# A four-layer graph network kernel: the value bias behind the second normalisation, and the head of the step in another order

**Profiler page.** One profiled execution on the slowest core, in us unless ns is written; L12 is line 12 of the kernel. 1 busy time (PEld: TensorE's weight loads), 2 busy tenths in 40 slices (PEclk: granted clock), 3 DMA queues, 4 the chain that ended last, 5 costly groups with the idle time before them and its releaser, 6 DMA issues.

```text
span 900.5 us, 25357 instructions
## 1 busy us (share of the span) xinstructions
PE 826.4 (92%) x10841; PEld 680.3 (76%) x10856; DVE 729.1 (81%) x1651; ACT 613.1 (68%) x732; POOL 298.4 (33%) x311
## 2 busy tenths in 40 slices
PE   5987999989999999999999899999999899983884
PEld 3665689857997589856998579975898579962883
DVE  3437787888979887888978898798879899786984
ACT  2564576777859685787758777687857768565641
POOL 2022432326314342325413262234323164134501
PEclk9998999999999999999999999999999999996897
DMA  9905116470378315491375603792274902930100
GB/s 181 151 25 93 49 52 111 74 169 1 96 97 143 93 48 95 74 164 47 95 97 100 136 2 104 87 168 67 71 97 79 169 14 71 126 65 25 58 18 23
DMA packets 166464, 77.40 MB, mean 86 GB/s; under 512 B 136624, under 2 KB 154160, under 8 KB 166352
## 3 DMA queue, kind: packets, MB, share of 16 engines
q1 hardware_dynamic: 156864, 58.48, 33.9%
q0 software_dynamic: 8448, 16.78, 10.6%
q10 hardware_dynamic: 1040, 0.52, 0.2%
HBM read 54.66 MB, written 4.33 MB: 66 GB/s over the span
## 4 chain that ended last, share of the span: by engine, by line
PE 68%; DVE 19%; ACT 5%; issue 4%; POOL 1%; POOLq 0%; DVEq 0%; ACTq 0%
PE ring L1299 18%; PE Z L1267 12%; PE ring L1245 12%; PE ring L1280 9%; PE Z L1316 6%; PE ring L1243 3%; DVE x L882 2%; PE ring L1181 2%; PE ring L1197 2%; DVE x L966 2%; DVE meanvar L875 2%; PE ring L1210 2%; DVE cmat L846 2%; DVE x L979 2%; DVE x L971 1%
## 5 line engine op out<-in xcount | busy, mean ns | idle before, releaser
L664 ACT ACTIVATE steps<-sjrow,steepsi 128x1024 bf16<-128x1024 f32 x248 | 266.4, 1138 | 96.5 <-DVE cmat L846 74.5
L846 DVE TENSOR_TENSOR cmat<-steps,adj 128x1024 f16<-128x1024 bf16 x180 | 153.8, 900 | 34.7 <-PE ring L1299 21.7
L1299 PE MATMUL ring<-vparts,cmat 128*128 128x66 bf16 x4416 | 146.6, 195 | 18.3 <-DVE vparts L994 7.7
L1299 PEld LDWEIGHTS ring<-vparts,cmat 128*128 128x128 f16 x4416 | 143.8, 98 | 19.9 <-issue 9.6
L1267 PEld LDWEIGHTS Z<-vv,probs 128*128 128x128 f32 x1024 | 123.1, 192 | 21.4 <-issue 17.2
L1245 PE MATMUL ring<-qT,xT 128*128 128x512 f32 x256 | 139.2, 625 | 0.0
L1267 PE MATMUL Z<-vv,probs 128*128 128x129 f32 x1024 | 123.4, 275 | 0.0
L680 ACT ACTIVATE probs<-ring 128x1024 f32<-128x1024 f32 x64 | 65.2, 1019 | 66.4 <-PE ring L1245 66.4
L488 POOL TENSOR_SCALAR vareps<-meanvar 128x4 f32<-128x4 f32 x64 | 13.5, 211 | 282.2 <-DVE meanvar L875 282.2
L791 DVE CUSTOM_DVE_ANT_0 ring<-ring,maskb 128x1024 f32<-128x1024 f32 x64 | 77.9, 1229 | 21.4 <-ACT maskb L602 11.6
L1280 PE MATMUL ring<-vparts,adj 128*128 128x132 bf16 x1536 | 94.0, 222 | 0.0
(11 more groups left out here) (131 smaller groups left out, 1336.8 us busy)
## 6 DMA issues: line engine op xcount, KB each, us to landing
adj<-in_adj_dram POOLq DMA_DIRECT2D x16, 1024.0 KB, 12.9
sjrow<-sj_rows SPq DMA_DIRECT2D x31, 512.0 KB, 4.0
out_dram<-x SPq DMA_DIRECT2D x16, 256.0 KB, 2.4
x<-in_x_dram SPq DMA_DIRECT2D x7, 512.0 KB, 4.2
adjT<-adj SPq DMA_TRANSPOSE x64, 3.4
cmat<-adj SPq DMA_TRANSPOSE x56, 4.5
x<-in_x_dram ACTq DMA_DIRECT2D x1, 512.0 KB, 4.4
small<-in_a_dram SPq DMA_DIRECT2D x1, 128.0 KB, 10.8
```

The costliest lines, as they stand in the source:

```text
L664: act.activation(steps[:, n % STEPS, :], sjrow[:, h % 2, :], ACT.Relu, bias=steepsi[:, t, h:h + 1], scale=STEEP).then_inc(step_made, 1)
L846: dve.tensor_tensor(c_of[:, t, :], steps[:, n % STEPS, :], adjs[o.parity][:, t, :], ALU.min)\
L1299: last = pe.matmul(s[:, jt, 0:VW], c_of[:, t, jt * P:(jt + 1) * P], vparts[:, t, h, part, :], start=t == 0 and part == 0, stop=t == T - 1 ...
```

**Old kernel.**

- median of 3 runs: 903.39 us (900.91 to 904.34)
- the profiled execution: 902.29 us
- its span, first to last instruction: 900.5 us
- PE busy: 826.4 us (92%)
- DVE busy: 729.1 us (81%)
- ACT busy: 613.1 us (68%)
- POOL busy: 298.4 us (33%)
- mean granted clock of TensorE: 0.968
- chain that ended last: PE 68%, DVE 19%, ACT 5%, issue 4%

**Task.**

```
x = layernorm(x + attention(x, adj, Wq, bq, Wk, Wv, bv))       # masked softmax(q k^T / sqrt(128)) v, v = x Wv^T + bv
x = layernorm(x + leaky(adj/deg @ x @ W1^T + b1, 0.01))        # mean over neighbours
x = layernorm(x + gat(x, adj, W2, a2))                         # 4 heads, softmax over i of leaky(s_i + s_j, 0.2)
x = layernorm(x + (D^-1/2 (adj+I) D^-1/2) @ x @ B3)            # normalised adjacency
```

**Change tried.** There are four edits, all within the functions shown above.

1. `bias_x0`: for graphs after the first, POOL's addition of `bv` also waits until both halves of layer 1's normalisation of the graph before are done.
2. S3 stands ahead of wh0 and not between wh0 and wh1, in TensorE's program and in `SEQ`.
3. ACT makes mask 4 behind the eviction of `x2T`, mask 5 behind that of wh1, masks 6 and 7 behind that of sj (from the second full step on; the masks of the first full step were made earlier already).
4. The turn of the largest s_i (L1223) stands ahead of the first score tile, and DVE's `top_si` ahead of tile 4's maximum.

```
         elif n < NB:
-            seq += of(n, ("s", 0), ("s", 1), ("s", 2)) + of(n - 1, ("wh", 0)) + of(n, ("s", 3)) \
-                + of(n - 1, ("wh", 1), ("sj", 0)) + of(n, ("s", 4))
+            seq += of(n, ("s", 0), ("s", 1), ("s", 2)) + of(n, ("s", 3)) \
+                + of(n - 1, ("wh", 0), ("wh", 1), ("sj", 0)) + of(n, ("s", 4))
...
                 pool.wait_ge(full["xT"], g.count(1, 1))
+                if g.base > 0:
+                    pool.wait_ge(normed[1], g.before().count(2, 2))
                 pool.tensor_tensor(x0[:, :, :], x0[:, :, :], bv_s[:, :].unsqueeze(1).broadcast_to([P, T, D]),
...
-                    for name, k in (("x2T", 0), ("wh", 0), ("wh", 1), ("sj", 0)):
+                    for name, k, tiles in (("x2T", 0, [4]), ("wh", 0, []), ("wh", 1, [5]), ("sj", 0, [6, 7])):
                         take_group(kind, o, name, k)
-                if kind == "full" and g.base > 1:
-                    make_maskb(g, range(4, T))
+                        if kind == "full" and g.base > 1:
+                            make_maskb(g, tiles)
...
                     largest_si(o)
+                    top_si(kind, o)
                     guards(kind, g, range(4, 5))
-                    top_si(kind, o)
...
                     head_inputs(kind, o, "x2T", 0)
+                    guard_scores(kind, g, 3)
                     head_inputs(kind, o, "wh", 0)
-                    guard_scores(kind, g, 3)
                     head_inputs(kind, o, "wh", 1)
...
                 if kind != "last":
+                    if kind == "full":
+                        turn_largest(kind, o)
                     for n in range(T):
                         scores(kind, g, n)
-                        if kind == "full" and n == 0:
-                            turn_largest(kind, o)
```

**Estimate beforehand.** TensorE bounds from the second score tile on, with holes at step boundaries. Six boundaries (7.5 us) plus the first (0.95) give 8.45 us off 902.29, 893.8; the median's 1.1 us makes 894.9, said as 895, range 892 to 901.5.

**Effect.** The edit saved 1.3% of the run time.

The changed kernel takes 890.17 us (median of 5 runs, 889.89 to 891.38), the kernel before, run beside it, 904.34 us (900.91 to 904.77). The medians differ by 14.2 us. The ratio is 0.9871, 95% interval 0.9845 to 0.9898: faster by 9.2 to 14.0 us, by 11.7 us in the middle. A second series of both gave 889.23 against 903.05 us, ratio 0.9849 [0.9826, 0.9873].

The account below looks back on a forecast made before the run.

Parts of the forecast that it names:

- What bounds the kernel: From the second score tile TensorE is busy 31.00 of 31 us; bringing that tile forward brings the step's rest forward.
- Edit 1: Boundary between full steps: delaying POOL's addition starts the cast of q 0.99 us earlier, the eviction of x2T 0.32 us.
- Edit 2: Head: wh0 starts 0.32 us earlier; sj, now waiting for DVE's fourth maximum, gains 0.34 us.
- Edits 3 and 4: From sj to the second score tile: two stacked waits go, 5.74 us instead of 6.65, 0.91 us less.
- The sum: Six boundaries between full steps at 1.25 us each, 7.5 us; with the first boundary 8.45 us.
- The first boundary: Boundary out of step "first": 0.95 us gained, 0.52 from earlier transposes and 0.43 from moving S3.
- the stall: First boundary: L882 takes 2.98 instead of 1.10 us beside the addition; without that, transposes start 0.52 us earlier.
- The guard is not held: Rival judged: the addition holds the second maximum's 128x1 guard, 0.25 us later at six boundaries, 896.4 us; chance 0.10.
- Maxima held: Rival: DVE's maxima cannot run beside the moved addition; 1.2 us lost a boundary, 911.4 us, slower; chance 0.07.
- Front only: Rival: DVE or ACT paces the scores stage, so the 0.91 us return as waits; 3.0 us gained, 900.4 us; chance 0.15.

Follow-up runs that it names:

- edits 2 to 4: Changed kernel without the addition's wait for both normalisation halves, all its other changes kept: 898.37 us against 901.98 for the kernel before, ratio 0.9959.
- the doubled one: Changed kernel with POOL's value-bias addition made twice in a row for graphs 1 to 7: 898.53 us, ratio 0.9957 to the kernel before.
- edit 1 alone: Kernel before with only POOL's addition waiting for both normalisation halves: 895.92 us against 901.98, ratio 0.9934.
- edits 1, 2: Kernel before with only the addition's wait and S3 ahead of wh0: 895.40 us against 901.98, ratio 0.9927.
- before, no addition: Kernel before with POOL's value-bias addition left out for graphs 1 to 7: 898.23 us against 903.20, ratio 0.9942.

**Why the prediction was right in its mechanism and short in its size.**

- **What bounds the kernel.** Right. Between the spread and the sums of masks nothing moved: 31.39 us in every trace and every experiment. What was won at the head was kept.
- **Edit 1.** Right at the six boundaries: 0.85 us of waiting for q (worked out 1.08), the transposes 0.78 us earlier (0.73), the eviction of x2T behind mask 3 (0.43 us earlier, worked out 0.32). The releases priced at 0.12, 0.16 and 0.10 us (v's eviction to S2, the second half to POOL, the fourth maximum to sj) are 0.06, 0.15 and 0.11 us in the trace after. The addition beside the maxima costs nothing, shown by leaving it out.
- **Edit 2.** The new wait of sj is there. Its size was too large: the fourth maximum starts 3.99 us behind the first, not 4.21, because before it had itself waited for S3. So sj gains 0.57 and not 0.34 us. This is the term of the sum that was mis-sized, 0.23 us six times, 1.4 us. A row that hints at it stood in the trace before: at the first boundary the fourth maximum is marked as waiting for S3, 0.48 us.

```profile
89.59 1.23 DVE L791 CUSTOM_DVE_ANT_0 ring<-ring,maskb 128x1024 f32<-128x1024 f32 x1 [0.48 <-PE ring L1181]
```

- **Edits 3 and 4.** 0.91 us worked out, 0.87 measured (1.44 less 0.57). But I counted them as two cures for two waits; either alone is enough. The order of the argument was right (mask 4 late, then the top maximum behind it), and its last step was missing: taking the top maximum out from behind tile 4's makes mask 4 harmless, and making mask 4 early makes the place of the top maximum harmless.
- **The sum.** The heads gave 8.6 us against 7.5 forecast.
- **The first boundary.** This is the step of the prediction that was wrong in its terms. It forecast 0.95 us, 0.52 for the stall and 0.43 for S3. The first pair of traces gave 0.95 us and the second 4.9 us, and the match of the first is luck. Where TensorE's clock was 1.00 from 84 to 92 us, this boundary takes 20.96 us with the stall (edits 2 to 4) and 19.09 us without it (the changed kernel's second trace), and 18.78 us when edit 2 is left out as well. So the stall is worth 1.87 us, and S3 costs 0.31 us there: the maxima are not far ahead, as I had it, but hold wh0 and sj. I had read the 0.52 us in a trace in which the guard products take 2.23 us, at a granted clock of 0.71 from 76 to 84 us; they take 1.24 us in the three traces just named.
- **The rivals.** The guard is not held: 0.14 to 0.15 us in all 7 places inside the addition of the changed kernel, and 0.15 us in all 14 inside the doubled one. The Trainium skill's rule (SBUF — State Buffer, on the single rule of the shared port pair) agrees for the maxima, which read one SBUF input and take 1.22 to 1.27 us beside the addition, and for the 128x1024 corrections, which are held until POOL's instruction ends. The Trainium skill says there of tensor_scalar that it can enter a mode that contends when its operands meet conditions. The prediction left the conditions out when it took the 128x1 guard to be held by that rule. Maxima held: refuted by the same rows. Front only: refuted, the 0.87 us behind sj stayed.

**What stays open.** The heads explain most of the gain and not all of it:

| | gain by the ratio, us | from the six heads | first boundary at full clock, estimate |
|---|---|---|---|
| changed kernel, first series | 9.2 to 14.0 | 8.6 | 1.6 |
| changed kernel, second series | 11.5 to 15.7 | 9.0 | 1.6 |
| edit 1 alone | 4.4 to 7.5 | 2.6 | 1.9 |
| edits 1, 2 | 5.3 to 7.8 | 3.4 | 1.6 |
| before, no addition | 3.3 to 7.3 | 2.6 | 1.9 |

The last column is worked out from the 1.87 us of the stall less, where edit 2 is in, its 0.31 us. With it three of the five lie inside their intervals, and the other two fall 0.3 and 0.9 us short of them. The rest is not shown. It may lie in the clock of the first boundary, which took 20.9, 21.0 and 24.0 us in the three traces with the stall and 18.8 to 21.0 us in the eleven without it. From 84 to 92 us the clock was 0.88 and 0.50 in the kernel before, 1.00 in edits 2 to 4, and 0.79 to 1.00 in the eleven. The whole runs point the same way, weakly. Their mean granted clock is 0.9716 over 69 runs of the kernel before and 0.9741 over 10 of the changed one, and among the 69 a clock higher by 0.001 goes with 0.43 us less, so by estimate this is worth about 1 us. Two other stretches vary in any kernel: the sums of layer 2 take 42.5 to 43.8 us a step, and step last 104.9 to 108.7 us.

**What to carry to other kernels.**

Ask for each edit which wait ends last once it is made, with the other edits in and with them out: here edit 1 gave 0.44 us, the other three 0.43 and all together 1.44, and of edits 3 and 4 either one gives the whole 0.87 us. When an instruction of one engine holds another engine, look for a stretch in which the other engine runs instructions that are not held, and check how long that stretch is: 2.36 us fitted, and twice as much cost 1.23 us a head. And where the granted clock of a stretch differs between traces of one kernel, take the price of that stretch from more than one trace, or from one in which the clock is full.

**What the runs showed of the hardware that was not expected.**

A 128x1 tensor_scalar f32 on DVE is not held by a running POOL instruction on two SBUF inputs (0.15 us, started at 396.37 within 395.50 to 397.86), while a 128x1024 f16 tensor_scalar started right behind it is (1.70 instead of 0.48 us, until just behind POOL's end at 397.86).

The sums of layer 2, 992 matmuls, take 42.47 us in one step and 43.48 in another of the same trace, at a clock of 1.00, with 0.65 us of TensorE idle time in the second for which the trace names no releaser ("issue"):

```profile
228.78:271.25 42.47, 42.47 (x993) 41.27 (x990) 35.27 (x85) 29.29 (x30) 10.04 (x13) 1.00 0.52 87
432.37:475.85 43.48, 42.83 (x993) 41.41 (x990) 36.17 (x88) 29.29 (x30) 11.23 (x14) 1.00 0.49 85
```

The longer sums lie in different steps in the two traces of one program (of the kernel before, the longest is 43.79 us in the fourth full step of one trace, where the other has 42.47 us).
